# Two cross-attentions and two feed-forward layers on eight cores: in the head-group steps the value products move to the step's end

## The chip, the cores and the metric

The kernel runs on the 8 cores of one Trainium2 chip (two dies of four cores). The time is the device time of the slowest core in microseconds (us). Each core works on its own 256 of the 2048 tokens, and nothing passes between cores. The engines of a core are TensorE (PE in the rows: matrix products and transposes; its weight loads are listed apart as PEld), VectorE (DVE), ScalarE (ACT), GpSimd (POOL) and the DMA queue of SyncE (SP). They run side by side, each in the order of its own list of instructions, and meet only by semaphores.

## The reference, cut to what matters

```
x = x + L0_xattn(layernorm(x), ctx)          # 4 x 512 tokens of 512, context 4 x 512 of 256
x = x + L0_ffn(layernorm(x))                 # 512 -> 2048 -> 512, gelu, router weight per token
# third layer, the one the change lies in: 32 heads of 16
q = rope(layernorm(x) @ Wq);  k, v = split(ctx @ Wkv);  k = rope(k)
w = softmax(q @ k.T / 4)                     # per head, over 512 keys
x = x + (w @ v) @ Wout + bout
x = x + layernorm(x) @ ternary(weight).T + bias
```

## The kernel before

The third layer's attention is done in 16 units: a unit is one block of 128 tokens (two per core) and four of the 32 heads. A list in the program, ATTENTION, fixes the order of all its pieces; every engine walks the same list and does its share of each entry. The list has a part START, then 16 steps, `attention_step(u)` for u = 0 to 15, then an end. A step holds work of several units, so that no engine has to wait for a result of the same step. The entries:

- `("S", u, 0)`: TensorE transposes the query stack of unit u (L583, two matmuls), ScalarE copies it into `qst` (L821, L822). It runs five units ahead.
- `("M", u, n)`: for head n of the unit, TensorE multiplies query by all 512 keys (L591, one matmul of 512 columns) into one of three banks, 5 to 7, taken in turn; VectorE reduces the bank to a negative maximum per query (L1043) and frees it. Runs three units ahead (`LEAD`). So the fourth M of a step needs the bank that the step's first M was reduced from, and so on round.
- `("RO", r, o)`: TensorE transposes the split maxima `nms` of unit r (L601) and the finished value products `ots` of unit o (L603) into bank 2. VectorE copies the maxima (L1070), from where two DMAs put them as extra rows into `qst`, and divides the output by its sum (L1074, L1076). The split into two parts is GpSimd's (L1187, L1189), after all four maxima of the unit.
- `("QK", u, n)`: scores of the unit for key block n, all four heads (L614, two matmuls of 256 columns), into bank 0 or 1 in turn; the maximum is subtracted by the extra rows. ScalarE takes the exponential (L841, `wt`) and frees the bank. So QK number k needs the exponential of number k - 2.
- `("AV", u, 0)`: value products of the unit (L625, `va` and `wt`), 16 matmuls of 17 output rows each in four column groups of the array (32 in the trace's count), into a quarter of bank 4; ScalarE copies the result to `ots` (L846).

FILL and FILL_MID put pieces of the output projection and the last layer into steps 11 to 15, which does not change. START holds filler matmuls ("HOT", L655).

The lists of engines other than TensorE follow the same entries: on ScalarE the exponentials of a step's QKs, the two copies of S and the copy of AV stand in the order of the entries, on VectorE the four reductions and the work of RO.

Of the kernel before, what the change touches and what calls it, by code (L numbers as in the profile page):

```python
# [24 lines left out]
B, S, D = 4, 512, 512  # L25
# [21 lines left out]
UNITS = T * QUADS  # L47
# [3 lines left out]
SCORE_BANKS = 2  # L51
MAX_BANKS = 3
LEAD = 3
WARM_UP = 18


# [8 lines left out]
def attention_step(u):  # L65


    v = u + LEAD
    order = [("M", v, 0), ("QK", u, 0), ("M", v, 1), ("QK", u, 1), ("AV", u - 1, 0), ("M", v, 2), ("QK", u, 2), ("M", v, 3), ("QK", u, 3)]
    order += FILL_MID.get(u, [])  # L70
    order += [("S", v + 2, 0)]
    order = [e for e in order if e[0] in FILL_KINDS or 0 <= e[1] < UNITS]
    return order + rows_and_output(v - 1, u - 1) + FILL.get(u, [])


def rows_and_output(r, o):

    return [("RO", r if r < UNITS else -1, o)] if r < UNITS or o >= 0 else []
# [3 lines left out]
FILL_KINDS = ("T", "OP", "OA", "X4T", "X4R", "X3R", "FF", "FO", "QP", "LM", "LN", "TA", "TS", "TW", "LV", "AZ", "HOT")  # L82
FILL_MID = {13: [("TW", 0, 0), ("TW", 0, 1)], 14: [("TW", 0, 2), ("TW", 0, 3)], 15: [("OA", 0, 0), ("LM", 0, 0), ("LN", 3, 0), ("T", 1, 1)]}
FILL = {11: [("TS", 0, 0)], 12: [("T", 0, 0)], 13: [("OP", 0, 0), ("OP", 0, 1), ("T", 1, 0)], 14: [("OP", 0, 2), ("OP", 0, 3)], 15: [("OP", 1, 0)]}
# [5 lines left out]
START += [("M", 1, 2), ("QP", 1, 1), ("M", 1, 3), ("S", 3, 0), ("TA", 0, 1), ("M", 2, 0), ("QP", 1, 2), ("M", 2, 1), ("TA", 0, 2), ("RO", 1, -1),  # L90
          ("M", 2, 2), ("S", 4, 0), ("M", 2, 3), ("HOT", 1, 4), ("TA", 0, 3)]
STEPS = [e for u in range(UNITS) for e in attention_step(u)]
STEPS += [("AV", UNITS - 1, 0), ("X4T", 0, 0), ("RO", -1, UNITS - 1), ("OP", 1, 1), ("T", 1, 2), ("OP", 1, 2), ("OP", 1, 3), ("X4R", 0, 0),
          ("OA", 1, 0), ("LM", 1, 0), ("FF", 0, 0), ("FF", 0, 1), ("FO", 0, 0), ("LN", 3, 1), ("HOT", 2, 6), ("FO", 0, 1), ("X4T", 1, 0), ("X4T", 1, 1),
# [48 lines left out]
def build(nc, t):  # L143
    with ExitStack() as ctx:
# [233 lines left out]
        def _(pe):  # L378
# [6 lines left out]
            pe.wait_ge(zeros_set, 1)  # L385
            for _ in range(WARM_UP):
                pe.matmul(bank[PLAN["KP", 1][0]].rearrange("p (r n) -> p r n", n=P), zeros, zeros.unsqueeze(1).to_broadcast([P, W // P, P]),
# [915 lines left out]
```

## Time and profile before

| | |
|---|---|
| median of the 2 runs | 180.75 us (177.95 and 183.55) |
| the profiled execution: its time | 178.7 us |
| its slowest core (core 1): span from first to last instruction | 176.8 us |
| spans of the 8 cores | 172.9 to 176.8 us |
| busy on core 1: PE, PEld, DVE, ACT, POOL | 94%, 79%, 76%, 69%, 56% of the span |

The time of an execution is the span of its slowest core and 1.9 us around it. All rows below are of core 1. A timeline row of several instructions of one kind (x2) gives the time from the start of the first to the end of the last. A matmul's time in a row holds its way through the array, so that rows of TensorE overlap: how often matmuls follow each other is read from their starts. Idle time in brackets is that of the engine just before the row, and what ended it.

### The profile page before, as it was taken

The numbers are of one execution on the slowest core, as the hardware profiler recorded it, in microseconds if no ns is written. First come the engines' busy times: TensorE is split into PE (matmuls) and PEld (weight loads), VectorE is DVE, ScalarE is ACT, GpSimd is POOL, SyncE is SP. The second block draws the span as 40 slices with busy tenths as digits, with TensorE's granted clock in tenths as the row PEclk, the third lists the DMA queues.
The fourth block names the chain that finished last, engine by engine and source line by source line (L and its number), as shares of the span: only waits on it lengthen the run. The fifth ranks groups of instructions, "written<-read, shape, count | busy, mean of one in ns | idle before, by whom it ended". The sixth has DMA issues, their size and how long they took to land.

```text
span 176.8 us, 3861 instructions; the slowest of 8 cores (172.9 to 176.8 us)
## 1 busy us (share of the span) xinstructions
PE 166.6 (94%) x1392; PEld 138.9 (79%) x1392; DVE 133.6 (76%) x245; ACT 121.3 (69%) x250; POOL 98.4 (56%) x168
## 2 busy tenths in 40 slices
PE   7989599979999999999999998999999999999993
PEld 6656388669898988898877776888888888887872
DVE  1849898789659967899241989788899898975571
ACT  4262679534499789998472559899899898777210
POOL 3059281499999790316112968877867811961240
PEclk9999759999999999999999999999999999999999
DMA  4899910396424440240014300000000000000011
GB/s 149 164 350 356 315 50 4 96 350 267 126 115 167 132 178 4 37 200 0 4 37 200 119 0 5 1 1 7 1 5 6 4 5 1 5 3 4 0 59 60
DMA packets 4210, 15.85 MB, mean 90 GB/s; under 512 B 480, under 2 KB 1248, under 8 KB 2784
## 3 DMA queue, kind: packets, MB, share of 16 engines
q1 hardware_dynamic: 4192, 15.62, 26.5%
q8 instruction: 11, 0.18, 0.4%
q14 instruction: 7, 0.06, 0.1%
HBM read 15.02 MB, written 0.52 MB: 88 GB/s over the span
## 4 chain that ended last, share of the span: by engine, by line
PE 80%; DVE 5%; DMA 5%; ACT 3%; issue 3%; POOL 2%; SPq 1%; DVEq 0%; POOLq 0%
PE banks L381 38%; PE banks L625 9%; PE banks L614 9%; PE banks L591 9%; DMA wkv<-in_wkv 5%; PE banks L495 3%; DVE xn L920 2%; PE banks L437 2%; PE banks L572 2%; PE banks L655 2%; ACT w2h L835 1%; PE banks L583 1%; DVE nmax L939 1%; POOL rstd L1106 1%; PE banks L603 1%
## 5 line engine op out<-in xcount | busy, mean ns | idle before, releaser
L1043 DVE TENSOR_REDUCE nmx<-banks 128x1 f32<-128x512 f32 x64 | 40.8, 681 | 5.1 <-PE banks L591 5.1
L841 ACT ACTIVATE wt<-banks 128x512 f32<-128x512 f32 x64 | 34.8, 596 | 6.2 <-PE banks L614 5.4
L591 PE MATMUL banks<-kst,qst 128*128 128x512 f32 x64 | 27.7, 438 | 0.0
L614 PE MATMUL banks<-qst,kst 128*128 128x256 f32 x128 | 25.5, 288 | 0.5 <-ACT wt L841 0.5
L614 PEld LDWEIGHTS banks<-qst,kst 128*128 128x128 f32 x128 | 21.5, 188 | 3.8 <-ACT wt L841 1.2
L1145 POOL TENSOR_TENSOR kstg<-kr,kstg 128x256 fp32r<-128x256 f32 x8 | 11.5, 1440 | 13.9 <-ACT kstg L769 13.9
L381 PE MATMUL banks<-x2h,w1h 128*128 128x256 f32 x64 | 18.2, 285 | 0.1
L381 PE MATMUL banks<-x2h,w1l 128*128 128x256 f32 x64 | 18.0, 281 | 0.0
L381 PE MATMUL banks<-x2l,w1h 128*128 128x256 f32 x64 | 17.9, 280 | 0.0
L625 PE MATMUL banks<-wt,va 128*17 128x128 f32 x512 | 17.1, 274 | 0.0
L1106 POOL TENSOR_TENSOR rstd<-veps,small_sb 128x1 f32<-128x1 f32 x8 | 5.2, 649 | 20.6 <-DVE veps L912 20.6
L591 PEld LDWEIGHTS banks<-kst,qst 128*128 128x128 f32 x64 | 12.0, 189 | 3.3 <-issue 2.5
L625 PEld LDWEIGHTS banks<-wt,va 128*17 128x17 f32 x512 | 12.6, 97 | 2.4 <-issue 0.4
L381 PE MATMUL banks<-w2h,gh 128*128 128x512 f32 x32 | 12.9, 404 | 0.0
L964 DVE TENSOR_TENSOR w2l<-w2r,w2h 128x2048 fp32r<-128x2048 f32 x4 | 9.1, 2286 | 4.8 <-ACT w2h L714 4.8
L381 PEld LDWEIGHTS banks<-x2h,w1h 128*128 128x128 f32 x64 | 12.1, 189 | 0.6 <-issue 0.5
L381 PE MATMUL banks<-w2l,gh 128*128 128x512 f32 x32 | 12.5, 391 | 0.0
L381 PE MATMUL banks<-w2h,gl 128*128 128x512 f32 x32 | 12.5, 391 | 0.0
L381 PEld LDWEIGHTS banks<-x2l,w1h 128*128 128x128 f32 x64 | 12.1, 188 | 0.1
L381 PEld LDWEIGHTS banks<-x2h,w1l 128*128 128x128 f32 x64 | 12.1, 189 | 0.0
L988 DVE TENSOR_TENSOR gl<-g,gh 128x512 fp32r<-128x512 f32 x8 | 10.7, 1370 | 1.6 <-ACT g L751 1.6
L1131 POOL TENSOR_TENSOR rbuf<-kr,sind 128x256 f32<-128x256 f32 x8 | 9.3, 1191 | 4.1 <-ACT kr L706 4.0
(182 smaller groups left out, 434.1 us busy)
## 6 DMA issues: line engine op xcount, KB each, us to landing
w1r<-in_w SPq DMA_DIRECT2D x4, 1024.0 KB, 12.2
w2r<-in_w SPq DMA_DIRECT2D x4, 1024.0 KB, 8.2
wkv<-in_wkv SPq DMA_DIRECT2D x2, 512.0 KB, 8.6
w1r<-in_l_wq SPq DMA_DIRECT2D x1, 1024.0 KB, 4.9
w2r<-in_l_wout SPq DMA_DIRECT2D x1, 1024.0 KB, 4.8
w2r<-in_l_wt SPq DMA_DIRECT2D x1, 1024.0 KB, 4.8
ct<-in_ctx SPq DMA_DIRECT2D x2, 256.0 KB, 3.9
x<-in_x SPq DMA_DIRECT2D x1, 512.0 KB, 8.5
```

What stands on the lines that cost most here:

```text
L381: mm = pe.matmul(dst, a_, b_, start=(first and n == 0), stop=(last and n == len(terms) - 1))
L495: tr = pe.transpose(dst[:, cols(i)].bitcast(F32R), kstg[:, q % 2, i, 2 * pr:2 * pr + 2, :].rearrange("p h r -> p (h r)"), ident_r[:])
L591: pe.matmul(wait_bank(pe, "M", (u, n)), qst[:, u % RING, n // 2, n % 2, :], kst[:, 2 * q + n // 2, :], start=True, stop=True).then_inc(fil ...
L614: mm = pe.matmul(bank[number % SCORE_BANKS][:, pr * 2 * P:(pr + 1) * 2 * P], kst[:, 2 * q + pr, cols(n)], qst[:, u % RING, pr].rearrange(" ...
L625: mm = pe.matmul(bank[4][32 * h:32 * h + HD + 1, cols(u % 4)], va[:, k, 4 * q + h, :], wt[:, (CT * u + k) % WT_RING, cols(h)], start=(k == ...
L841: act.activation(wt[:, number % WT_RING, :], bank[number % SCORE_BANKS], ACT.Exp, scale=float(HD) ** -0.5).then_inc(exp_done, 1)
L964: dve.tensor_tensor(w2l[c % SLOTS][:], w2r[c % SLOTS][:], f32(w2h[c % SLOTS][:]), ALU.subtract).then_inc(w2_los, 1)
L988: dve.tensor_tensor(gl[:, c % 2, f, :], g[:, c % 2, f, :], f32(gh[:, c % 2, f, :]), ALU.subtract).then_inc(g_lo, 1)
L1043: dve.tensor_reduce(nmx[:, u, n:n + 1], group(dve, "M", (u, n)), AX.X, ALU.max, negate=True).then_inc(emptied("M", (u, n)), 1)
L1106: pool.tensor_tensor(rstd[:, n, i:i + 1], veps[:, n, i:i + 1], minus_half, ALU.pow).then_inc(ln_rstd, 1)
L1131: last = pool.tensor_tensor(r2[:, :, :, e], z2[:, :, :, 1 - e], sind[:, i, :, e].unsqueeze(1).to_broadcast([P, H, 2 * HALF]), ALU.mult)
L1145: pool.tensor_tensor(sv[:, :, :, 2, :], src, f32(sv[:, :, :, 0, :]), ALU.subtract).then_inc(kst_done, 1)
```

## The change

In steps 0 to 12 (u below UNITS - LEAD) the order of a step's entries becomes: score product first, then a maximum, a score product, two maxima, a score product, a maximum, a score product, the query transposes, RO, and AV of the unit before at the very end. RO takes the output of the unit before last (u - 2 in place of u - 1), since AV of the last one stands behind it now. Step 13, the first without maxima, gets one more RO for the output that is then left over; steps 13 to 15 keep their order.

```diff
+MIXED_FROM = UNITS - LEAD
...
     v = u + LEAD
-    order = [("M", v, 0), ("QK", u, 0), ("M", v, 1), ("QK", u, 1), ("AV", u - 1, 0), ("M", v, 2), ("QK", u, 2), ("M", v, 3), ("QK", u, 3)]
-    order += FILL_MID.get(u, [])
-    order += [("S", v + 2, 0)]
-    order = [e for e in order if e[0] in FILL_KINDS or 0 <= e[1] < UNITS]
+    if u < MIXED_FROM:
+        order = [("QK", u, 0), ("M", v, 0), ("QK", u, 1), ("M", v, 1), ("M", v, 2), ("QK", u, 2), ("M", v, 3), ("QK", u, 3)] + FILL_MID.get(u, [])
+        order += [("S", v + 2, 0)]
+        order = [e for e in order if e[0] in FILL_KINDS or 0 <= e[1] < UNITS]
+        return order + rows_and_output(v - 1, u - 2) + ([("AV", u - 1, 0)] if u else []) + FILL.get(u, [])
+    order = [("QK", u, 0), ("QK", u, 1)] + (rows_and_output(UNITS, u - 2) if u == MIXED_FROM else [])
+    order += [("AV", u - 1, 0), ("QK", u, 2), ("QK", u, 3)] + FILL_MID.get(u, [])
     return order + rows_and_output(v - 1, u - 1) + FILL.get(u, [])
```

In the lists that follow, `banks<-kst,qst` is M, `banks<-qst,kst` QK, `banks<-wt,va` AV, `ident_r,qstg` S, and `nms` and `ots` are the two halves of RO; line numbers after the change are four higher. On TensorE, from one AV to the next in the middle of the attention, before:

```order
L625 MATMUL banks<-wt,va 17x128 x16
L591 MATMUL banks<-kst,qst 128x512
L614 MATMUL banks<-qst,kst 128x256 x2
L591 MATMUL banks<-kst,qst 128x512
L614 MATMUL banks<-qst,kst 128x256 x2
L583 MATMUL banks<-ident_r,qstg 128x128 x2
L601 MATMUL banks<-ident_r,nms 8x128
L603 MATMUL banks<-small_sb,ots 128x128
L591 MATMUL banks<-kst,qst 128x512
L614 MATMUL banks<-qst,kst 128x256 x2
L591 MATMUL banks<-kst,qst 128x512
L614 MATMUL banks<-qst,kst 128x256 x2
```

and on TensorE in the same place after the change:

```order
L629 MATMUL banks<-wt,va 17x128 x16
L618 MATMUL banks<-qst,kst 128x256 x2
L595 MATMUL banks<-kst,qst 128x512
L618 MATMUL banks<-qst,kst 128x256 x2
L595 MATMUL banks<-kst,qst 128x512 x2
L618 MATMUL banks<-qst,kst 128x256 x2
L595 MATMUL banks<-kst,qst 128x512
L618 MATMUL banks<-qst,kst 128x256 x2
L587 MATMUL banks<-ident_r,qstg 128x128 x2
L605 MATMUL banks<-ident_r,nms 8x128
L607 MATMUL banks<-small_sb,ots 128x128
L629 MATMUL banks<-wt,va 17x128 x16
```

Before, an AV stands between the first two and the last two scores of a step, and the transposes lie half-way between two AVs; now all four scores and all four maxima follow each other without it, and AV comes right behind the transposes. On ScalarE in the same steps, where `wt` is an exponential, `qst` a half of the stack copy and `ots` the copy of AV, before:

```order
L841 ACTIVATE wt<-banks 128x512 x2
L821 ACTIVATE qst<-banks 64x2x128
L822 ACTIVATE qst<-banks 64x2x128
L841 ACTIVATE wt<-banks 128x512 x2
L846 ACTIVATE ots<-banks 128x128
L841 ACTIVATE wt<-banks 128x512 x2
```

and after, again on ScalarE:

```order
L850 ACTIVATE ots<-banks 128x128
L845 ACTIVATE wt<-banks 128x512 x4
L825 ACTIVATE qst<-banks 64x2x128
L826 ACTIVATE qst<-banks 64x2x128
L850 ACTIVATE ots<-banks 128x128
L845 ACTIVATE wt<-banks 128x512 x4
```

The copy of AV moved from between a step's exponentials to behind the stack copies, and the four exponentials of a step are now one row. VectorE's list keeps its order (four reductions, then RO's work), as do GpSimd's and the queue's.

## Rows read from the trace of the kernel before

**Rows 1.** Busy time by engine in ten microseconds; PEclk is TensorE's granted clock.

```profile
core 1: us, PE busy (x) PEld busy (x) DVE busy (x) ACT busy (x) POOL busy (x), PEclk, DMA share, GB/s
130.00:140.00 10.00, 10.00 (x148) 8.48 (x144) 8.80 (x22) 8.83 (x22) 7.63 (x25) 1.00 0.02 4
```

**Rows 2.** Timeline of TensorE over one step: start, time, what.

```profile
132.42 0.40 PE L614 MATMUL banks<-qst,kst 128*128 128x256 f32 x2
132.75 1.07 PE L625 MATMUL banks<-wt,va 128*17 128x128 f32 x32
133.75 0.50 PE L591 MATMUL banks<-kst,qst 128*128 128x512 f32 x1
134.08 0.40 PE L614 MATMUL banks<-qst,kst 128*128 128x256 f32 x2
134.32 0.40 PE L591 MATMUL banks<-kst,qst 128*128 128x512 f32 x1
...
134.79 0.28 PE L583 MATMUL banks<-ident_r,qstg 128*128 128x128 f32 x2
...
134.97 0.27 PE L603 MATMUL banks<-small_sb,ots 128*128 128x128 f32 x1
135.00 0.48 PE L591 MATMUL banks<-kst,qst 128*128 128x512 f32 x1
135.32 0.41 PE L614 MATMUL banks<-qst,kst 128*128 128x256 f32 x2
...
136.13 1.07 PE L625 MATMUL banks<-wt,va 128*17 128x128 f32 x32
```

**Rows 3.** Timeline of ScalarE over the same step.

```profile
132.90 1.09 ACT L841 ACTIVATE wt<-banks 128x512 f32<-128x512 f32 x2
133.89 0.28 ACT L846 ACTIVATE ots<-banks 128x128 f32<-128x128 f32 x1
134.52 1.09 ACT L841 ACTIVATE wt<-banks 128x512 f32<-128x512 f32 x2 [0.35 <-PE banks L614]
```

**Rows 4.** Timeline of VectorE over the same step.

```profile
134.28 1.29 DVE L1043 TENSOR_REDUCE nmx<-banks 128x1 f32<-128x512 f32 x2 [0.36 <-PE banks L591]
135.49 0.27 DVE L1070 COPY mrow<-banks 8x128 f32<-8x128 f32 x1
...
136.02 1.28 DVE L1043 TENSOR_REDUCE nmx<-banks 128x1 f32<-128x512 f32 x2
```

**Rows 5.** Timeline of GpSimd: the split of a unit's maxima.

```profile
135.76 0.20 POOL L1187 TENSOR_SCALAR nms<-nmx 128x4 fp32r<-128x4 f32 x1 [0.83 <-DVE nmx L1043]
```

**Rows 6.** Costliest groups: busy time and mean ns of one, then idle before.

```profile
L1043 DVE TENSOR_REDUCE nmx<-banks 128x1 f32<-128x512 f32 x64 | 40.8, 681 | 5.1 <-PE banks L591 5.1
L841 ACT ACTIVATE wt<-banks 128x512 f32<-128x512 f32 x64 | 34.8, 596 | 6.2 <-PE banks L614 5.4
```

**Rows 7.** Timeline of TensorE in step 0 and at the end of step 1.

```profile
110.26 0.50 PE L614 MATMUL banks<-qst,kst 128*128 128x256 f32 x2 [0.49 <-ACT wt L841]
...
114.64 0.27 PE L603 MATMUL banks<-small_sb,ots 128*128 128x128 f32 x1
```

**Rows 8.** Timeline of ScalarE in steps 0 and 1.

```profile
109.61 2.28 ACT L841 ACTIVATE wt<-banks 128x512 f32<-128x512 f32 x4
111.78 0.37 ACT L821 ACTIVATE qst<-banks 64x256 fp32r<-64x256 f32 x1
...
112.56 1.09 ACT L841 ACTIVATE wt<-banks 128x512 f32<-128x512 f32 x2
```

**Rows 9.** Timeline of TensorE's weight loads: a load that waited, and an undisturbed one.

```profile
110.26 0.30 PEld L614 LDWEIGHTS banks<-qst,kst 128*128 128x128 f32 x2 [0.82 <-ACT wt L841]
...
134.20 0.19 PEld L591 LDWEIGHTS banks<-kst,qst 128*128 128x128 f32 x1
```

**Rows 10.** The chain that ended last, near the start: start, time, what.

```profile
35.26 1.06 DVE xn L920
36.36 0.66 PE banks L425 x4
```

## The prediction

> **What bounds the kernel now.** I read the busy time by stretches first. In the steps of the attention TensorE is busy without a break at the full granted clock of 1.00, the level of 2.4 GHz, while VectorE, ScalarE and GpSimd have 1.2 to 2.4 us of every 10 left [rows 1]. So the change acts on TensorE's list, and I ask two things: does its work per step change, and does it wait where it did not.
>
> TensorE's timeline over one step gives the work [rows 2]. Starts tell the slots: a QK takes 134.08 to 134.32, M and the next QK together 134.32 to 134.79, so 0.235 us each. The two S matmuls and the maxima's transpose take 0.18 (134.79 to 134.97), the transpose of the outputs and an M 0.35 (134.97 to 135.32), so 0.12 for the former. AV takes 1.00 (132.75 to 133.75). The piece ahead of AV and the piece behind it have 0.33 to themselves (132.42 to 132.75, 133.75 to 134.08), 0.10 more than their slot. Sum: 8 x 0.235 + 0.18 + 0.12 + 1.00 + 2 x 0.10 = 3.18 + 0.20 = 3.38, which is the distance of two AVs (136.13 - 132.75). Nothing in it is a wait for another engine.
>
> The other engines wait once in a step each, ScalarE 0.35 for scores [rows 3], VectorE 0.36 for maxima [rows 4]. They are not far from being full, and that is what decides here: a new order can leave TensorE's work alone and still ask them for results earlier.
>
> **Work that only moves.** The same matmuls run, and each step still has one entry into AV and one way out. If both still cost 0.10 each, a step's work stays 3.38. QK in place of M behind AV, two maxima in a row, and transposes ahead of AV have no row that shows them; all are full-width loads as those in the rows, so I take 0 for them. Bounds: the 0.10 ahead of AV may vanish (below nothing, 12 AVs in steps 1 to 12, -1.2 us; a rival below) or another 0.10 may appear at the pair of maxima (13 steps, +1.3).
>
> **Maxima in the new order, price per step.** Let T be the time at which AV's slot ends. The new slots are: QK0 to T + 0.335, M0 to 0.57, QK1 to 0.805, M1 to 1.04, M2 to 1.275, QK2 to 1.51, M3 to 1.745, QK3 to 1.98. M3 needs the bank of M0. M0 begins at T + 0.335 and shows 0.40 until its end, as an M behind a QK does [rows 2]; VectorE starts 0.03 after that end (133.75 + 0.50 = 134.25, reduction at 134.28) [rows 2, 4], so at T + 0.765; a reduction takes 0.68 [rows 6]; TensorE goes on 0.04 after VectorE's end (35.26 + 1.06 = 36.32, next at 36.36) [rows 10]. That is T + 1.485, and M3's slot starts at T + 1.51. That looks in time by 0.025, but a matmul's weights are loaded ahead of it, in the undisturbed case 0.12 (134.20 for the matmul at 134.32) [rows 2, 9], and a load that had to wait starts together with its matmul, at 110.26 both [rows 7, 9]. Then a piece takes 0.335 and not 0.235, as behind AV. M3 thus ends at 1.485 + 0.335 = 1.82 in place of 1.745: **0.08 per step**. In the old order M3 came an AV later than M0, with 1.0 us more for the same reduction.
>
> QK2 needs the exponential of QK0. QK0 behind AV shows 0.50, and ScalarE starts 0.04 after an end (134.08 + 0.40, 134.52) [rows 2, 3], so at T + 0.54; 0.596 for an exponential [rows 6] and 0.05 until TensorE goes on (109.61 + 0.596, 110.26) [rows 6 to 8] give T + 1.19. QK2 then ends at 1.525 and not 1.51. These 0.015 lie inside M3's 0.08, since M3 waits until 1.485 anyway. QK3 needs QK1's exponential, half a pair of 1.09 later (0.50) [rows 3]: T + 1.69, ahead of the load that M3's delay leaves it (1.82 - 0.10). It fits.
>
> Do VectorE and ScalarE get round in the step of 3.38 + 0.08 = 3.46? VectorE: from T + 0.765 four reductions 0.605 apart (134.28 to 135.49 for two), to T + 3.185, RO's work 0.53 (135.49 to 136.02) [rows 4], to 3.715; its next reduction is due at 3.46 + 0.765 = 4.225. It has 0.5 to spare, so lateness does not build up. ScalarE: the last exponential starts 0.44 after QK3's start, at T + 2.26, the stack copies 0.50 later and take 0.78 (111.78 to 112.56) [rows 8], to 3.54; AV's end shows 0.07 behind its slot, at 3.53; its copy of 0.28 [rows 3] ends at 3.82, which is T' + 0.36 of the next step, and the next exponential is due at T' + 0.54. It has 0.18 to spare.
>
> Eleven steps, 2 to 12, pay this: 11 x 0.08 = **0.9 us**.
>
> **The first steps, once.** In step 0 the scores already wait for ScalarE until 110.26 [rows 7], and they stay there, since three maxima and two scores stand ahead of that QK as before. Step 1 used to hide ScalarE's lag under its first AV; now AV stands at its end. Scores of step 1 begin when the third exponential of step 0 is out: it starts at 110.26 + 0.50 + 0.04 = 110.80, ends at 111.40, and QK0 starts at 111.45 and ends at 111.785. M0 ends at 112.02. QK1 needs the fourth (109.61 + 2.28 = 111.89, so 111.94) [rows 8] and ends at 112.28, M1 and M2 at 112.75. QK2 needs step 1's first exponential, which stands behind the stack copies and starts at 112.56 [rows 8]: 112.56 + 0.596 + 0.05 = 113.21, so TensorE waits 0.46. QK2 ends at 113.545, M3 at 113.78, QK3, whose exponential frees its bank at 113.71, at 114.05, S and the maxima at 114.23, AV with its 0.10 at 115.33. The same work was done at 114.64 before, when the output transpose was next [rows 7]. **0.7 us**, paid once; ends 0.2 (without that wait) and 1.2 (with a second one like step 0's 0.49 [rows 7]).
>
> **Edits with one answer.** RO takes an older output, so it waits for a copy that has been done for a step; step 13's extra RO holds the one output transpose that step 0 to 12 no longer have. The maxima reach GpSimd 0.2 before T' and their transpose stands at T' + 2.1; its split starts 0.19 after VectorE's end (134.28 + 1.29 = 135.57, then 135.76) with two pieces of about 0.20 [rows 4, 5], so over 1.5 us are left for its other work. Queue: the row DMAs start after the copy of the maxima; from its end to the first score that needs them were 135.49 + 0.27 = 135.76 to 135.32 + 3.38 = 138.70 before, 2.9 us [rows 2, 4], now from T + 3.46 to two steps on, T + 6.92, 3.5 us. No cost.
>
> **Sum.** 0.7 + 0.9 = 1.6 us on TensorE's chain, which has full busy time from there on. The profiled execution took 178.7 with a span of 176.8, so I predict **180.3 us**, 0.9% more. The median of 180.75 stands between two runs 5.6 us apart; 178.7 is near the faster, and I forecast for runs of that kind. About 2% is also what a measurement of this kernel can tell from no change.
>
> **Rival 1: the load gets ahead, the steps cost nothing.** If M3's weights are loaded while its bank is still in use, M3 starts in its slot, as 1.485 is before 1.51. Then only the first steps cost: 178.7 + 0.7 = **179.4**. For it: 0.025 us of margin. Against it: the load at 110.26 stood idle for 0.82 until ScalarE released it [rows 9]. The Trainium skill, "TensorE: Matmul & The Clock Gate", Part 2, says that TensorE's queue pulls weight loads ahead of running matmuls into a background buffer; by that rule alone this rival would hold, and the row shows that a load with a wait of its own does not go ahead of it.
>
> **Rival 2: faster.** The 0.10 ahead of AV belongs to QK as predecessor, and behind short transposes it is gone: 12 x 0.10 = 1.2 us back, with rival 1 178.7 + 0.7 - 1.2 = **178.2**, without it 179.1. Against it: the same 0.10 stands behind AV, where the next piece is an M [rows 2], so it looks like the change between AV's column groups and the full array. The Trainium skill, "TensorEngine Tiling (Array Packing)", Tiling Modes, says that a change of tiling mode drains TensorE; by that rule the gap stays whatever comes ahead.
>
> **Rival 3: slower.** A release by VectorE takes as long to reach a waiting engine as it takes to GpSimd, 0.19 and not 0.04 [rows 4, 5]. Then M3's load starts at T + 1.635, M3 ends at 1.97, each step costs 0.225: 11 x 0.225 + 0.7 = 3.2, **181.9**. From 0.23 us on it passes 2% (182.3). Against it: TensorE's own 0.04 [rows 10].
>
> **How the numbers follow.** Forecast 0.50, rival 1 0.25, rival 2 0.08, rival 3 0.10, other ways 0.07. The range reaches from rival 2 to rival 3 at its 2% point, **178.2 to 182.3**; it holds the bounds of the first steps (-0.5, +0.5) and most of those at the moved pieces. Faster by over 2% would need 175.1, below every case: 0.03. Slower by over 2%: half of rival 3 and some of the rest, 0.10. Within 2%: 0.87.
>
> **What the profile after would show.** AVs 3.46 apart in steps 2 to 12 (3.38: rival 1; 3.36 or less: rival 2; 3.6: rival 3), with M3's weight load waiting for VectorE's reduction in each; one wait of half a microsecond for an exponential at step 1's third score; exponentials starting 0.54 after AV's slot ends; no wait at the row DMAs or GpSimd. I am wrong if ScalarE's copy of AV ends later than T + 0.54, since then every step waits for ScalarE, or if a piece's slot changes with its neighbours.

## The result

| | before | after |
|---|---|---|
| median of all runs | 179.01 us (26 runs) | 181.19 us (27 runs) |
| ratio of undisturbed runs | 1 | 1.0074, 95% interval 1.0039 to 1.011 |
| profiled execution, its slowest core's span | 178.7, 176.8 | 180.76, 179.0 |

The medians hold runs in which the cores of a die ran at a lower granted clock, the ratio does not. The kernel got slower by about 0.7%, 1.3 us. The two profiled cores reach step 0 at different times (108.43 and 108.93 us), which the change does not touch; from step 0's first matmul to the last eight matmuls of the kernel it is 172.73 - 108.43 = 64.30 us before and 174.86 - 108.93 = 65.93 after. **1.63 us more**, and this is the measure used below, since it leaves out what happens ahead of the change.

Ten microseconds in the middle answer to [rows 1]. TensorE still has no break; of TensorE the row shows nothing but fewer matmuls (144 for 148):

```profile
130.00:140.00 10.00, 10.00 (x144) 8.38 (x143) 8.54 (x20) 9.12 (x21) 7.56 (x23) 1.00 0.01 4
```

The timeline of TensorE over one step after the change (start, time, what) answers to [rows 2]:

```profile
118.27 1.07 PE L629 MATMUL banks<-wt,va 128*17 128x128 f32 x32
119.27 0.50 PE L618 MATMUL banks<-qst,kst 128*128 128x256 f32 x2
119.61 0.39 PE L595 MATMUL banks<-kst,qst 128*128 128x512 f32 x1
119.84 0.40 PE L618 MATMUL banks<-qst,kst 128*128 128x256 f32 x2
120.07 0.63 PE L595 MATMUL banks<-kst,qst 128*128 128x512 f32 x2
120.54 0.43 PE L618 MATMUL banks<-qst,kst 128*128 128x256 f32 x2
120.81 0.48 PE L595 MATMUL banks<-kst,qst 128*128 128x512 f32 x1
121.12 0.40 PE L618 MATMUL banks<-qst,kst 128*128 128x256 f32 x2
...
121.55 0.28 PE L607 MATMUL banks<-small_sb,ots 128*128 128x128 f32 x1
121.75 1.07 PE L629 MATMUL banks<-wt,va 128*17 128x128 f32 x32
```

The AVs are 3.48 apart, 3.46 to 3.49 in steps 2 to 10. Beside the first score behind AV (0.34, as the piece behind AV took before) two pieces take more than their 0.235: the third score (120.54 to 120.81) and the fourth maximum (120.81 to 121.12), 0.11 together. The pair of maxima takes 0.47, two plain slots, and the way from the output transpose to AV costs 0.08 (121.55 + 0.12 to 121.75), about what the way from a score to AV did (0.10). TensorE's weight loads of the same step, the third score's and the fourth maximum's, answer to [rows 9]:

```profile
120.46 0.30 PEld L618 LDWEIGHTS banks<-qst,kst 128*128 128x128 f32 x2 [0.20 <-ACT wt L845]
120.78 0.19 PEld L595 LDWEIGHTS banks<-kst,qst 128*128 128x128 f32 x1
```

VectorE's timeline in that step answers to [rows 4]:

```profile
120.04 2.48 DVE L1047 TENSOR_REDUCE nmx<-banks 128x1 f32<-128x512 f32 x4 [0.45 <-PE banks L595]
122.44 0.27 DVE L1074 COPY mrow<-banks 8x128 f32<-8x128 f32 x1
```

The load of the fourth maximum starts 0.03 ahead of its matmul. VectorE's first reduction ends at 120.04 + 0.68 = 120.72, 0.06 before that load. But of the engines the list of waits names ScalarE alone for TensorE in these steps (engine and line, what it waited for: us in total, times, longest):

```profile
PEld banks L618 <- ACT wt L845: 2.1, 11, 0.2
```

Which of the two costs the time is the first question for the experiments. TensorE's timeline in step 1 answers to [rows 7]:

```profile
112.03 0.47 PE L618 MATMUL banks<-qst,kst 128*128 128x256 f32 x2
...
112.82 0.63 PE L595 MATMUL banks<-kst,qst 128*128 128x512 f32 x2
113.71 0.51 PE L618 MATMUL banks<-qst,kst 128*128 128x256 f32 x2 [0.26 <-ACT wt L845]
...
114.81 1.07 PE L629 MATMUL banks<-wt,va 128*17 128x128 f32 x32
```

and ScalarE's there to [rows 8]:

```profile
110.10 2.28 ACT L845 ACTIVATE wt<-banks 128x512 f32<-128x512 f32 x4
112.28 0.37 ACT L825 ACTIVATE qst<-banks 64x256 fp32r<-64x256 f32 x1
112.66 0.38 ACT L826 ACTIVATE qst<-banks 64x256 fp32r<-64x256 f32 x1
113.06 2.28 ACT L845 ACTIVATE wt<-banks 128x512 f32<-128x512 f32 x4
```

Step 1's third score was due at 112.82 + 0.47 = 113.29 and starts at 113.71, 0.05 after step 1's first exponential ends (113.06 + 0.60). AV number 0 ends its slot at 115.81, 6.88 after step 0's start; the same work was done after 114.64 - 108.43 = 6.21 before [rows 7]. The difference is 0.67 us.

### The profile page after: what moved, and what is told of

Same layout as the page of the kernel before. It is cut to its first block, busy times and chain, and to the rows that moved or that the text cites. A ratio compares the mean times of both kernels' runs of the same rounds, so it can differ in the third digit from the quotient of the medians.

```text
span 179.0 us, 3862 instructions; the slowest of 8 cores (174.7 to 179.0 us)
## 1 busy us (share of the span) xinstructions
PE 167.4 (94%) x1392; PEld 138.2 (77%) x1392; DVE 133.2 (74%) x245; ACT 123.3 (69%) x250; POOL 98.0 (55%) x168
## 4 chain that ended last, share of the span: by engine, by line
PE 77%; DVE 5%; ACT 5%; DMA 5%; issue 3%; POOL 2%; SPq 1%; DVEq 0%; POOLq 0%
PE banks L385 38%; PE banks L618 10%; PE banks L629 9%; PE banks L595 8%; DMA wkv<-in_wkv 5%; PE banks L499 3%; DVE xn L924 2%; PE banks L576 2%; PE banks L659 2%; PE banks L441 1%; ACT wt L845 1%; ACT w2h L839 1%; DVE nmax L943 1%; POOL rstd L1110 1%; PE banks L587 1%
## 5 line engine op out<-in xcount | busy, mean ns | idle before, releaser
L1047 DVE TENSOR_REDUCE nmx<-banks 128x1 f32<-128x512 f32 x64 | 40.0, 682 | 6.1 <-PE banks L595 6.1
L845 ACT ACTIVATE wt<-banks 128x512 f32<-128x512 f32 x64 | 35.5, 597 | 4.2 <-PE banks L618 1.2
L618 PE MATMUL banks<-qst,kst 128*128 128x256 f32 x128 | 26.7, 297 | 0.9 <-ACT wt L845 0.8
L618 PEld LDWEIGHTS banks<-qst,kst 128*128 128x128 f32 x128 | 20.6, 188 | 7.5 <-ACT wt L845 4.1
L595 PE MATMUL banks<-kst,qst 128*128 128x512 f32 x64 | 24.4, 419 | 0.0
L595 PEld LDWEIGHTS banks<-kst,qst 128*128 128x128 f32 x64 | 11.1, 188 | 1.0 <-ACT qst L826 0.4
L752 ACT ACTIVATE gh<-banks,small_sb 128x256 fp32r<-128x256 f32 x16 | 6.7, 478 | 6.3 <-PE banks L385 6.3
```

Source lines behind the costliest of these rows:

```text
L595: pe.matmul(wait_bank(pe, "M", (u, n)), qst[:, u % RING, n // 2, n % 2, :], kst[:, 2 * q + n // 2, :], start=True, stop=True).then_inc(fil ...
L618: mm = pe.matmul(bank[number % SCORE_BANKS][:, pr * 2 * P:(pr + 1) * 2 * P], kst[:, 2 * q + pr, cols(n)], qst[:, u % RING, pr].rearrange(" ...
L752: act.activation(gh[:, c % 2, f % FPC, :], src[:, j * N:(j + 1) * N], ACT.Gelu_apprx_tanh, bias=b1[:, f:f + 1])
L845: act.activation(wt[:, number % WT_RING, :], bank[number % SCORE_BANKS], ACT.Exp, scale=float(HD) ** -0.5).then_inc(exp_done, 1)
L1047: dve.tensor_reduce(nmx[:, u, n:n + 1], group(dve, "M", (u, n)), AX.X, ALU.max, negate=True).then_inc(emptied("M", (u, n)), 1)
```

## The experiments

All are read from timelines of TensorE: the distance from step 0's first matmul to AV number 0, the distances of AVs in steps 3 to 10, and the time from step 0's first matmul to the last eight matmuls. From core to core of one run a distance differs by a few hundredths, the last column by up to 0.2, unless a wider range is given. Theory A is the prediction's: VectorE's release of a bank costs each step its time. Theory B: ScalarE does, as the list of waits has it.

| kernel | to AV 0 | AVs apart | to the end |
|---|---|---|---|
| before | 3.98 | 3.38 to 3.40 | 64.30 |
| after | 5.88 | 3.47 to 3.49 | 65.93 |
| first reduction halved | 5.88 | 3.41 to 3.42 | 65.2 |
| first exponential halved | 5.88 | 3.47 to 3.49 | 65.9 |
| AV's move alone | 5.88 | 3.63 to 3.66 | 67.8 |
| scores first alone | 4.20 | 3.60 to 3.63 | 67.0 |
| scores first, third exponential halved | 4.20 | 3.55 to 3.57 | 66.2 |
| new order from step 2 | 3.95, next AV 5.29 | 3.47 to 3.49 | 65.84 |
| before, weight piece in step 10 | 3.47 | 3.38 to 3.40, but 3.39 to 3.80 in step 4 by core; 3.79 in step 11 | 64.1 to 64.5 |
| after, weight piece in step 11 | 5.22 | 3.47 to 3.49 | 65.5 |
| before, weight pieces early | 3.47 | 3.38 to 3.40 | 63.8 |

**VectorE or ScalarE.** Two kernels, each the changed one with one instruction per unit made shorter.

```diff
-dve.tensor_reduce(nmx[:, u, n:n + 1], group(dve, "M", (u, n)), AX.X, ...
+src = group(dve, "M", (u, n))[:, 0:256 if n == 0 else W]
+dve.tensor_reduce(nmx[:, u, n:n + 1], src, AX.X, ...
```

> The changed kernel, with one thing less: of the first head of a unit (M number 0) VectorE reduces only the first 256 of the 512 keys, so that head's subtracted maximum is over half of its keys. The first reduction of a step gets about 0.27 us shorter (0.68 to about 0.41). Theory A (the step's fourth maximum waits for the bank that the first is reduced from): its weight load, 1.51 us after AV's slot ends in the changed kernel, is released at about 1.24, ahead of its slot; only the 0.02 to 0.04 of the third score's wait for ScalarE is left: AVs 3.40 to 3.42 us apart in steps 3 to 10 (3.48 in the changed kernel, 3.38 before). Theory B (the step waits for ScalarE's exponential, the only wait the profile lists for it): nothing changes, 3.48.

```diff
-act.activation(wt[:, number % WT_RING, :], bank[number % SCORE_BANKS], ACT.Exp, ...
+c = slice(0, 256 if n == 0 and u >= 2 else W)
+act.activation(wt[:, number % WT_RING, c], bank[number % SCORE_BANKS][:, c], ACT.Exp, ...
```

> The changed kernel, with one thing less: from unit 2 on, of a unit's first score block ScalarE takes the exponential of the first 256 of 512 columns only (two of the four heads; the value products of the other two read older numbers there). That exponential gets about 0.2 us shorter. Theory A: the third score comes in its slot, the fourth maximum still waits for its bank: AVs 3.46 to 3.48 apart in steps 3 to 10, the listed wait for ScalarE gone. Theory B: 3.38 to 3.40 apart.

The timeline of TensorE with the first reduction halved:

```profile
128.37 1.07 PE L629 MATMUL banks<-wt,va 128*17 128x128 f32 x32
...
130.64 0.42 PE L618 MATMUL banks<-qst,kst 128*128 128x256 f32 x2
130.90 0.40 PE L595 MATMUL banks<-kst,qst 128*128 128x512 f32 x1
131.13 0.42 PE L618 MATMUL banks<-qst,kst 128*128 128x256 f32 x2
...
131.78 1.07 PE L629 MATMUL banks<-wt,va 128*17 128x128 f32 x32
```

its weight loads of the third score and the fourth maximum:

```profile
130.56 0.30 PEld L618 LDWEIGHTS banks<-qst,kst 128*128 128x128 f32 x2 [0.19 <-ACT wt L845]
130.78 0.19 PEld L595 LDWEIGHTS banks<-kst,qst 128*128 128x128 f32 x1
```

and TensorE with the first exponential halved:

```profile
128.77 1.07 PE L629 MATMUL banks<-wt,va 128*17 128x128 f32 x32
...
131.04 0.40 PE L618 MATMUL banks<-qst,kst 128*128 128x256 f32 x2
131.28 0.50 PE L595 MATMUL banks<-kst,qst 128*128 128x512 f32 x1
131.62 0.40 PE L618 MATMUL banks<-qst,kst 128*128 128x256 f32 x2
...
132.25 1.07 PE L629 MATMUL banks<-wt,va 128*17 128x128 f32 x32
```

with the weight load of its fourth maximum:

```profile
131.28 0.19 PEld L595 LDWEIGHTS banks<-kst,qst 128*128 128x128 f32 x1
```

With a shorter reduction the fourth maximum has its load 0.12 ahead again and takes a plain 0.23; the wait for ScalarE is still listed, 0.19 long, and the steps are 3.41. With a shorter exponential no wait for ScalarE is listed in the steps, the third score has its plain slot, and the fourth maximum takes 0.34, its load 1.51 after AV's slot (131.28 - 129.77) as in the changed kernel (120.78 - 119.27): the step stays 3.48. Both went as theory A had it. The wait that the list names costs nothing as long as the other is there; taking away the wait for VectorE's bank, which the list does not name, gives back 0.07 a step, and 0.03 of ScalarE's wait is then left. (Single times were 180.01 and 180.82 us beside 177.94 for before on the same chip.)

**AV's move alone.** In steps 0 to 12 of the changed kernel the maximum first:

```diff
-order = [("QK", u, 0), ("M", v, 0), ("QK", u, 1), ("M", v, 1), ("M", v, 2), ("QK", u, 2), ...
+order = [("M", v, 0), ("QK", u, 0), ("M", v, 1), ("QK", u, 1), ("M", v, 2), ("QK", u, 2), ...
```

> The value products at the step's end behind the transposes as in the changed kernel, but maxima and scores in turn as before (maximum first). The fourth maximum is then in time (the first one starts at once behind AV and its bank is free 1.25 after AV, the fourth's slot at 1.51). The first score comes one slot later than in the changed kernel: its exponential starts 0.78 after AV and frees its bank at 1.42; the third score's slot is at 1.28. Theory A's arithmetic: the third score ends at 1.76 instead of 1.51, a step costs 0.25 more than before, AVs 3.62 to 3.65 apart, some 2.7 us in eleven steps and 0.7 to 1.0 at the first ones: about 3.5 us more than before. Rival (only the pair of maxima costs time, AV's place is free): 3.38.

Weight loads of a step in this kernel (AV's slot ends at 129.03):

```profile
130.45 0.30 PEld L618 LDWEIGHTS banks<-qst,kst 128*128 128x128 f32 x2 [0.30 <-ACT wt L845]
```

130.45 is 1.42 after AV, as worked out, and the kernel takes 3.5 us more than before in the trace (its one time was 181.28 us). So the exchange of maxima and scores, which is the other half of the change, repairs most of what AV's move costs: 3.65 becomes 3.48.

**Scores first alone.** In the kernel before:

```diff
+if u < UNITS - LEAD:
+    order = [("QK", u, 0), ("M", v, 0), ("QK", u, 1), ("M", v, 1), ("AV", u - 1, 0), ("M", v, 2), ("QK", u, 2), ("M", v, 3), ("QK", u, 3)]
```

> The kernel before, with scores first in steps 0 to 12 (QK, M, QK, M, AV, M, QK, M, QK) and AV in the middle, RO as before. Theory A: AV's 1.0 us stands between the first two reductions and the bank of the fourth, and between the first two exponentials and the third score; no wait in steps 2 to 12: AVs 3.38 to 3.40 apart, first steps within 0.1 us of before. Rival (scores first cost by themselves): above 3.42.

A miss: 3.62, and the first steps 0.22 later than before in place of at most 0.1. (Its one time, 187.09, is of no use here, as one core reached step 0 some 8 us later than the others.) TensorE's timeline across the border of two steps:

```profile
138.72 0.27 PE L605 MATMUL banks<-small_sb,ots 128*128 128x128 f32 x1
139.02 0.47 PE L616 MATMUL banks<-qst,kst 128*128 128x256 f32 x2
139.33 0.40 PE L593 MATMUL banks<-kst,qst 128*128 128x512 f32 x1
```

and ScalarE's last exponentials of the step ahead:

```profile
138.28 1.09 ACT L843 ACTIVATE wt<-banks 128x512 f32<-128x512 f32 x2 [0.36 <-PE banks L616]
```

I had looked at the waits inside a step and not at the one across its border. The next step's first score needs the bank of this step's third one, whose exponential runs from 138.28 to 138.88; the score was due at 138.72 + 0.12 = 138.84 with its load 0.10 earlier, and its end comes 0.25 late. The list of waits names no engine for its load. To see whether it is this exponential, it was halved:

```diff
-act.activation(wt[:, number % WT_RING, :], bank[number % SCORE_BANKS], ACT.Exp, ...
+c = slice(0, 256 if n == 2 and u >= 2 else W)
+act.activation(wt[:, number % WT_RING, c], bank[number % SCORE_BANKS][:, c], ACT.Exp, ...
```

> The kernel with only the maxima and scores exchanged (AV in the middle), and from unit 2 on the exponential of the third score block is taken of 256 of its 512 columns (the value products of two heads read older numbers there). That exponential ends some 0.2 us earlier. If the 3.62 us of its steps come from the first score of a step, which needs the bank of the third score of the step before and now stands right behind the transposes, the steps fall to about 3.40. If they come from VectorE or from the exchange itself, they stay at 3.62.

TensorE's timeline across the border in this kernel (its one time was 180.50 us):

```profile
132.66 0.27 PE L605 MATMUL banks<-small_sb,ots 128*128 128x128 f32 x1
132.75 0.47 PE L616 MATMUL banks<-qst,kst 128*128 128x256 f32 x2
133.06 0.44 PE L593 MATMUL banks<-kst,qst 128*128 128x512 f32 x1
133.33 0.50 PE L616 MATMUL banks<-qst,kst 128*128 128x256 f32 x2
133.66 0.40 PE L593 MATMUL banks<-kst,qst 128*128 128x512 f32 x1
```

The weight load of the second score there:

```profile
133.33 0.30 PEld L616 LDWEIGHTS banks<-qst,kst 128*128 128x128 f32 x2
```

and ScalarE's exponentials of the third and fourth score:

```profile
132.22 1.06 ACT L844 ACTIVATE wt<-banks 128x256 f32<-128x256 f32 x2 [0.36 <-PE banks L616]
```

The first score starts in its slot now (132.75) and ends 0.05 late, where it was 0.25. But the second one takes 0.33: it waits for the fourth score's exponential, which ends at 133.28, 0.05 ahead of that load, and which the first score's lateness had covered. The steps are 3.56 and not 3.40. The cause holds for the first score; the price that is left had to be worked out for both banks, and I did it for one.

**Whose 0.7 us are the first steps'?** The changed kernel with the old order in steps 0 and 1 (RO of step 2 then without an output):

```diff
+FIRST_NEW = 2
...
+    if u < FIRST_NEW:
+        order = [("M", v, 0), ("QK", u, 0), ("M", v, 1), ("QK", u, 1), ("AV", u - 1, 0), ("M", v, 2), ("QK", u, 2), ("M", v, 3), ("QK", u, 3), ("S", v + 2, 0)]
+        return [e for e in order if e[1] >= 0] + rows_and_output(v - 1, u - 1)
...
-        return order + rows_and_output(v - 1, u - 2) + ([("AV", u - 1, 0)] if u else []) + FILL.get(u, [])
+        return order + rows_and_output(v - 1, u - 2 if u > FIRST_NEW else -1) + ([("AV", u - 1, 0)] if u else []) + FILL.get(u, [])
...
-                    sp.wait_ge(rows_copied, u - FIRST_ROWS + 1)
+                    sp.wait_ge(rows_copied, sum(ROWS_AT[w][1] >= 0 for w in range(u + 1)))
```

> The changed kernel, but steps 0 and 1 keep the old order (AV in the middle of step 1); the new order begins with step 2. As the prediction put it (the 0.7 us of the first steps is step 0's lag of ScalarE, which the AV of step 1 used to hide), that cost is gone: about 0.9 us more than before, ten steps of 0.09. Rival: the 0.7 is the price of AV's move itself, paid once in whichever step first has AV only at its end, since that step's third score finds no AV between itself and the exponential that frees its bank: then a wait of about 0.5 us stands at the third score of step 2, its AV comes 0.7 later than before, and the whole is about 1.5 to 1.6 us more than before.

TensorE there:

```profile
112.71 1.07 PE L633 MATMUL banks<-wt,va 128*17 128x128 f32 x32
...
116.01 0.62 PE L599 MATMUL banks<-kst,qst 128*128 128x512 f32 x2
116.89 0.50 PE L622 MATMUL banks<-qst,kst 128*128 128x256 f32 x2 [0.26 <-ACT wt L849]
...
118.00 1.07 PE L633 MATMUL banks<-wt,va 128*17 128x128 f32 x32
```

The wait went along: step 2's third score starts at 116.89 and was due at 116.48 (116.01 + 0.47). In all it is 65.84, 1.54 more than before, as the rival had it; the ratio to before is 1.0144 (1.009 to 1.0197). The second test takes away step 0's lag instead. A piece of the last layer's weight scale (`TA`, L835 before the change, 0.75 us on ScalarE) stands ahead of the first exponential; it was moved in the changed kernel

```diff
-          ("M", 2, 2), ("S", 4, 0), ("M", 2, 3), ("HOT", 1, 4), ("TA", 0, 3)]
+          ("M", 2, 2), ("S", 4, 0), ("M", 2, 3), ("HOT", 1, 4)]
...
+FILL_MID = {11: [("TA", 0, 3)], 13: ...
```

> The changed kernel with the same piece taken from ahead of step 0 into step 11 behind its last score. If the 0.7 us of the first steps is step 0's lag, it is gone here: about 0.9 to 1.1 us more than the kernel before without that move's own gain, so near or below the kernel before. If it is the price of AV's move, step 1's third score still waits 0.5 us and the kernel gains only what the piece gains by itself (0.7): 0.8 to 1.0 us more than the kernel before. AVs 3.48 apart.

and, for comparison, in the kernel before, with the same first two lines and

```diff
+FILL = {10: [("TA", 0, 3)], 11: ...
```

> The kernel before with one of four pieces of the last layer's weight scale (ScalarE's sum of absolute values, 0.75 us) taken from just ahead of step 0 to the end of step 10. It stood ahead of the first exponential. The third score of step 0 then starts in its slot and not 0.6 to 0.75 later, and steps 11 and 12 have no stack copies, so ScalarE has room there: 0.6 to 0.8 us less than before, AVs 3.38 to 3.40 apart all along. Rival: the wait only moves into step 1 (ScalarE needs 3.0 us for a step in which TensorE without AV needs 2.2): under 0.3 us gained.

In the changed kernel step 0's wait is gone, and step 1's third score waits on: TensorE on core 1 of that run,

```profile
107.78 0.62 PE L595 MATMUL banks<-kst,qst 128*128 128x512 f32 x2
108.72 0.50 PE L618 MATMUL banks<-qst,kst 128*128 128x256 f32 x2 [0.31 <-ACT wt L845]
```

due at 108.25, started at 108.72. AV number 0 comes 0.66 earlier than in the changed kernel, but 1.75 later than with the same move in the kernel before (5.22 and 3.47), about the 1.90 between after and before (5.88 and 3.98). So of the 0.67 some 0.15 goes with step 0's lag, and 0.52 stays. To the end it is 65.5, 1.2 more than before and not the 0.8 to 1.0 expected, as the piece costs 0.19 where it stands now (in step 11 an AV comes 3.77 after the last, 3.58 in the changed kernel). Its ratio to before is 1.0103 (1.0042 to 1.0165).

What the rows of the changed kernel show of the cause: from step 0's first exponential (110.10) to step 1's (113.06) ScalarE works without a break, four exponentials and two stack copies in 2.96 us. TensorE's own work of such a step without AV and output transpose is 2.06 (8 x 0.235 + 0.18). So TensorE has to wait for ScalarE until AVs stand in the steps. With AV a step is 3.38 or more and ScalarE needs 2.96 and 0.28 for its copy, so it keeps up, and the price is paid once. This is read from the rows; no kernel with a shorter list on ScalarE tested it.

In the kernel before the move gains 0.5 at the first steps. Of that 0.32 is lost in step 11, where an AV comes 3.79 after the last (3.47 before), and on most cores some more in step 4, where on the profiled core a score's weight load waits for one of the row DMAs:

```profile
120.80 0.30 PEld L614 LDWEIGHTS banks<-qst,kst 128*128 128x128 f32 x2 [0.26 <-DMA qst<-mrow]
```

The distance of AVs is 3.57 there, 3.39 on core 1, 3.80 on core 6. Why the rows come late in that run is open. The ratio is 0.9978 (0.9907 to 1.0048), no difference. My expectation of 0.6 to 0.8 missed both.

**The weight pieces earlier.** ScalarE has a wait of 1.75 us earlier in START of the kernel before:

```profile
105.42 0.38 ACT L821 ACTIVATE qst<-banks 64x256 fp32r<-64x256 f32 x1 [1.75 <-PE banks L583]
```

The pieces go there:

```diff
-START += [("M", 1, 2), ("QP", 1, 1), ("M", 1, 3), ("S", 3, 0), ("TA", 0, 1), ... ("TA", 0, 2), ... ("HOT", 1, 4), ("TA", 0, 3)]
+START += [("M", 1, 2), ("TA", 0, 1), ("TA", 0, 2), ("QP", 1, 1), ("M", 1, 3), ("S", 3, 0), ("TA", 0, 3), ... ("HOT", 1, 4)]
```

> The kernel before, with two of the four pieces of the last layer's weight scale (0.74 us each on ScalarE) taken ahead of the query stack of unit 3, where ScalarE waited 1.75 us in START, and the fourth behind it, so that none stands just ahead of step 0. The first exponential then starts about 0.45 earlier against step 0's first matmul, as with the piece at the end of step 10, but nothing is pushed into step 11. From step 0's first matmul to AV number 0: 3.48 (before 3.98); all later distances of AVs as before; to the last layer's last matmul 63.8 (before 64.3): about 0.5 us or 0.3% less. Rival: ScalarE's list in START is late at another place (a stack copy that TensorE then waits for) and the gain is lost there: 64.2 or more.

63.8 in the trace, 0.5 less, with all later distances as before. The timed ratio is 0.9968 with an interval of 0.9922 to 1.0015: the median of 12 runs is 177.83 beside 178.72, and the interval just holds 1. The trace shows the gain behind step 0; the times do not prove that the whole kernel is faster.

## Why the prediction was right or wrong, point by point

- **The base of the forecast: wrong.** The step "The median of 180.75 stands between two runs 5.6 us apart; 178.7 is near the faster, and I forecast for runs of that kind" put 180.3 below the median shown. Read against that median it foretells a slightly faster kernel, and the kernel got slower, by 0.7% (0.4 to 1.1%), with a median of 181.19 that lies in the stated range. The term of the sum that failed is its base: 178.7 was put in for the kernel before where the table gave 180.75. The sum said 0.9% more, and 0.7% was measured; with 26 runs the median of before is 179.01, which the profile's 178.7 is near and the median of two, one of them 183.55, is not. But a time beside a median of two runs should have been given as that median and the sum, or the reader told the number on both bases. As a bare number it says the opposite of its own working.
- **The sum: right in size.** 1.6 forecast on TensorE's chain, 1.63 in the traces, 1.3 by the ratio, whose interval of 0.7 to 2.0 holds it.
- **Per step: right place, 0.08 forecast, 0.09 measured.** Slots, the 0.04 from VectorE's end and the load that cannot go ahead give M3's load at T + 1.485; in the trace it is 120.78 - 119.27 = 1.51. The exponential at T + 0.54 is there too (119.81), and the third score's 0.015 is 0.03. Halving the reduction shows that VectorE's bank is the cause, against the list of waits.
- **The first steps: 0.7 right in place and size (0.67), its cause wrong for the most part.** Step 1's third score was to start at 113.21; it starts at 113.71 on a core that reached step 0 0.50 later, so just there. This came out because step 1's first exponential starts where it did before (112.56, and 113.06 - 0.50), which the prediction read off a row, and not because of the cause that it gave. The prediction has "Step 1 used to hide ScalarE's lag under its first AV" follow from step 0's late score. Two kernels show that the price is paid in whichever step first has no AV between its second and third score, and that 0.52 of it stays when step 0's score is in time. It is paid once, as the exponentials of all later steps start 0.54 after AV's slot.
- **Work that only moves: right.** 0 taken for QK behind AV, the pair of maxima and the way from transposes to AV; rows of after show 0.34, 0.47 and 0.08, where 0.34, 0.47 and 0.10 were taken.
- **Rival 1 (the load goes ahead) failed:** with the bank late, M3's load starts 0.03 ahead of its matmul, with the bank early 0.12. The Trainium skill, "TensorE: Matmul & The Clock Gate", Part 2, has weight loads pulled ahead of running matmuls; the trace agrees for a load without a wait (130.78 for 130.90) and shows that one whose bank is not free stays behind. **Rival 2 failed:** the gap ahead of AV is still there, 0.08. The Trainium skill, "TensorEngine Tiling (Array Packing)", Tiling Modes, has a drain at each change of tiling mode; by that rule the gap stays, and the trace agrees. **Rival 3 failed:** VectorE's end to the load is 0.06, not 0.19.

## What to carry to other kernels

Where one engine is busy without a break, as here, a new order of the same work can lose by waits that the old one did not have. Work out for every ring of banks how long stands between its use and its next use, across the border of the loop too, and put the long piece of other work inside the tightest ring. Here a bank had to be free when the weight load was due, 0.12 ahead of the slot, so a forecast margin of 0.025 us was a loss of 0.08. A list of waits can name one wait and miss the one that costs the time; to learn which one it is, shorten each cause by itself.

## What was not expected of the hardware

In the profile's lists a wait for a bank can stand nowhere: the fourth maximum's load shows no idle time, as the loads ahead of it had just ended, and TensorE counts as fully busy in these ten microseconds though 0.10 of every 3.48 us is lost. The distance of starts shows it.
